# Attention and a mixture of experts on one core: the order in which units of V are projected in the first steps

## The edit

The list of units by step is cut in another way: step 2 projects units 5 and 6 in place of unit 5, step 3 unit 7 in place of 6, and step 4 unit 8 in place of 7 and 8. TensorE, ScalarE, VectorE and `bank_plan` all take their order from this list. No instruction is added or taken away.

```diff
     if k < 5:
-        return ((2, 3), (4,), (5,), (6,), (7, 8))[k]
+        return ((2, 3), (4,), (5, 6), (7,), (8,))[k]
     return (k + 4,)
```

## The program it belongs to

```python
def proj(W, bias):
    y = jnp.tanh(states @ W + bias)
    return y.reshape(b, s, h, d).transpose(0, 2, 1, 3)
q, k, v = (proj(Wq, bq), proj(Wk, bk), proj(Wv, bv))
alpha = jnp.einsum('bhqd,bhkd->bhqk', q, k) / jnp.sqrt(jnp.float32(d))
alpha = jnp.where(causal, alpha, jnp.finfo(jnp.float32).min)
ctx = jnp.einsum('bhqk,bhkd->bhqd', jax.nn.softmax(alpha, axis=-1), v)
x = layernorm(x + jnp.tanh(ctx @ Wo + bo))
# then: each token goes to the expert with the largest affinity, and a last layernorm
```

## Where the time went without the edit

| | before |
|---|---|
| time, median of 3 | 305.65 us (305.32 to 306.34) |
| profiled execution, its time / its span | 305.14 / 303.0 us |
| TensorE matmuls busy | 276.5 us (91%) |
| VectorE busy | 227.2 us (75%) |
| ScalarE busy | 228.3 us (75%) |
| granted TensorE clock, mean | 0.986 |

### Profiler output for the unedited kernel

The page is one execution under the profiler, slowest core; times in us unless marked ns, Lnnn a source line. Parts: engine busy times, 40 slices in busy tenths (PEclk is TensorE's granted clock), DMA queues, the critical chain, the costliest instruction groups (busy, mean ns, idle before and its releaser), DMA issues.

```text
span 303.0 us, 7423 instructions
## 1 busy us (share of the span) xinstructions
PE 276.5 (91%) x2808; PEld 232.1 (77%) x2808; DVE 227.2 (75%) x575; ACT 228.3 (75%) x429; POOL 105.7 (35%) x140
## 2 busy tenths in 40 slices
PE   7989899999999999999999999998797849999970
PEld 7658678787887788788778888886686649999960
DVE  1789976776678997868899786689886615979880
ACT  4499787878888788888878888986865419888860
POOL 6033211312432421454342145424207500546552
PEclk9999999999999999999999999999999979999996
DMA  6769999980000000000000000000001064666510
GB/s 192 229 173 346 313 272 273 275 195 2 2 1 2 2 0 3 11 10 11 11 0 2 2 10 11 11 9 2 1 2 38 28 193 143 204 206 208 185 32 1
DMA packets 31719, 27.37 MB, mean 90 GB/s; under 512 B 1771, under 2 KB 25270, under 8 KB 31684
## 3 DMA queue, kind: packets, MB, share of 16 engines
q1 hardware_dynamic: 29828, 24.48, 29.2%
q0 software_dynamic: 1248, 2.14, 2.2%
q10 hardware_dynamic: 608, 0.28, 0.4%
HBM read 9.46 MB, written 11.78 MB: 70 GB/s over the span
## 4 chain that ended last, share of the span: by engine, by line
PE 72%; DVE 12%; ACT 7%; issue 4%; POOL 2%; DMA 1%; POOLq 0%; DVEq 0%; ACTq 0%
PE ps_work L1001 8%; PE ps_scores L1055 7%; PE ps_scores L1254 7%; PE ps_work L1002 6%; PE ps_work L1003 6%; PE ps_scores L1049 5%; PE ps_work L996 4%; PE ps_ctx L1084 4%; PE ps_ctx L1086 3%; PE ps_ctx L1085 3%; PE ps_scores L1265 3%; PE ps_proj L1265 3%; DVE p_lo L678 3%; PE ps_work L1037 2%; PE ps_proj L1001 2%
## 5 line engine op out<-in xcount | busy, mean ns | idle before, releaser
L417 POOL TENSOR_SCALAR_AFFINE_SELECT probs<-probs 128x512 f32<-128x512 f32 x64 | 46.7, 751 | 131.9 <-ACT probs L496 131.8
L496 ACT ACTIVATE probs<-ps_scores,log_factor 128x1024 f32<-128x1024 f32 x64 | 54.2, 899 | 15.6 <-PE ps_scores L1049 15.4
L678 DVE TENSOR_TENSOR p_lo<-probs,p_hi 128x1024 f16<-128x1024 f32 x64 | 58.7, 959 | 3.6 <-ACT p_hi L503 3.6
L503 ACT CAST p_hi<-probs 128x1024 f16<-128x1024 f32 x64 | 50.2, 837 | 0.2 <-POOL probs L417 0.2
L1055 PE MATMUL ps_scores<-w2T 64*128 64x256 f32 x256 | 50.2, 390 | 0.0
L1049 PEld LDWEIGHTS ps_scores<-w2T 64*128 64x128 f32 x256 | 35.6, 187 | 13.1 <-issue 11.6
L1084 PEld LDWEIGHTS ps_ctx<-v_hi,p_hi 128*128 128x128 f16 x384 | 34.7, 98 | 12.1 <-issue 8.4
L481 ACT ACTIVATE w2T<-ps_work,small 128x512 f32<-128x512 f32 x64 | 40.7, 693 | 2.5 <-PE ps_work L1003 2.4
L1049 PE MATMUL ps_scores<-w2T 64*128 64x128 f32 x256 | 42.0, 285 | 0.0
L1084 PE MATMUL ps_ctx<-v_hi,p_hi 128*128 128x65 f16 x384 | 38.4, 195 | 3.2 <-DVE p_lo L678 1.7
L1085 PE MATMUL ps_ctx<-v_lo,p_hi 128*128 128x64 f16 x384 | 38.2, 193 | 0.0
(11 more groups left out here) (185 smaller groups left out, 643.3 us busy)
## 6 DMA issues: line engine op xcount, KB each, us to landing
slots<-fill SPq DMA_DIRECT2D x4, 2244.0 KB, 21.1
w1n<-wb SPq DMA_DIRECT2D x23, 259.0 KB
w2n<-in_L_ffn_w_dram SPq DMA_DIRECT2D x1, 2048.0 KB, 15.1
w2n<-slots SPq DMA_DIRECT2D x19, 66.0 KB, 2.3
x_all<-in_L_attn_states_dram SPq DMA_DIRECT2D x1, 768.0 KB, 8.2
wb<-in_L_attn_Wq_dram SPq DMA_DIRECT2D x2, 256.0 KB, 3.8
wb<-in_L_attn_Wk_dram SPq DMA_DIRECT2D x2, 256.0 KB, 4.2
wb<-in_L_attn_Wv_dram SPq DMA_DIRECT2D x2, 256.0 KB, 4.4
```

Source lines behind the costliest of these rows:

```text
L417: pool.affine_select(out=v, in_=v, compare_op=ALU.is_ge, fill=0.0, base=0, pattern=[[0, 4], [1, P]], channel_multiplier=-1).then_inc(probs ...
L496: act.activation(probs[:, g % 2, cols], ps[:, cols], ACT.Exp, scale=DH ** -0.5, bias=log_factor[:]).then_inc(exp_done, 1)
L503: act.copy(p_hi[:, g % 2, cols], probs[:, g % 2, cols]).then_inc(p_hi_ready, 1)
L678: dve.tensor_tensor(p_lo[:, g % 2, cols], probs[:, g % 2, cols], p_hi[:, g % 2, cols], ALU.subtract).then_inc(probs_ready, 1)
```

## Timing with the edit

The edit hardly moved the run time (+0.42%).

| | before | after |
|---|---|---|
| time, median of 6 | 305.92 us (305.32 to 306.36) | 307.56 us (305.75 to 308.03) |
| ratio after / before | | 1.0042, 95% interval 1.0023 to 1.0061 |
| profiled execution, its time / its span | 305.14 / 303.0 us | 307.11 / 305.0 us |
| granted TensorE clock, mean | 0.986 | 0.981 |

A forecast was written before the change was run, and what follows sets the result against it. TensorE was taken to bound these steps, save for three waits on VectorE; 2.56 us lost less 2.2 us won, or 0.35 us more, gave 306.0 us, with 305.2 to 306.9 us in 8 of 10 cases.

The forecast's parts named there:

- The new wait: Step 2: unit 6 waits for cT_lo of context 0, starting at 33.35 us instead of 30.79 us, 2.56 us lost.
- The old waits: Steps 3 and 4: three waits of TensorE on VectorE, 0.9, 0.6 and 0.7 us, together 2.2 us, should go.
- The sum of the new wait and the old ones: Steps 2 to 4 on TensorE: 2.56 us lost less 2.2 us won, given as 0.35 us more.
- TensorE carries that to the end: From step 4 to the kernel's end: the 0.35 us more stays as it is, giving 306.0 us, no change.
- The strongest way to the other side: Later exp and p_lo bring back waits ahead of contexts and V, 1.3 us: 307.3 us; slower by over 0.3%: chance 0.18.

## Afterwards

### Why the forecast of no change was wrong

The kernel got slower, 307.56 us against 305.92 us (ratio 1.0042, 1.0023 to 1.0061), where 306.0 us and no change had been forecast. **The main cause: the second unit of V in step 2 makes TensorE idle for 2.29 us, and behind that its clock can fall from 2.4 to 1.2 GHz; the half-speed stretch costs 1.6 us.** One profile of the changed kernel shows the fall (a run of 307.11 us), one does not (305.66 us). By their times 13 of its 18 runs, at 306.79 to 309.03 us, go with the first and five, at 305.66 to 305.77 us, with the second; these groups are inferred, as only two runs were profiled.

- *The new wait was forecast rightly.* The second unit of a step takes the PSUM bank that the step's transposed context holds until VectorE has written cT_lo, its low part. Unit 6, the second one of step 2, was to start at 33.35 us, 2.56 us late; it started at 33.26 us, 2.46 us late. VectorE, the engine that ends the wait, is busy for 2.33 of the 2.40 us from 30.9 to 33.3 us.
- *The old waits went, as forecast.* TensorE's waits on VectorE ahead of the first projection of step 3 (0.9 us), ahead of the contexts of step 3 (0.6 us lost) and ahead of the second unit of step 4 (0.7 us lost) are not in the profile after. That the second unit brings its wait with it was shown by moving it to step 3 alone: the wait came back there with 0.47 us idle, and the kernel took 305.54 us, the same as before.
- *The sum of the new wait and the old ones, 0.35 us more, was right for the order of the work.* In a run of the changed kernel whose clock stayed up, step 5 began 0.34 us later than before, counted from the first projection; with the wait filled by idle multiplications it was 0.39 us.
- *The step that failed: "TensorE carries that to the end", that is, nothing but the 0.35 us would be added.* The sum took TensorE after the idle stretch for as fast as TensorE before it. In the profile after, the granted clock is 0.50 from 33.9 to 37.2 us, matmuls of 0.40 us take 0.63 us, and step 5 begins 1.95 us later than before: 0.34 us for the order and 1.61 us for the clock. A sum of waits has no term for this.
- *The strongest way to the other side, 307.3 us, came near in time by luck.* It had the old waits ahead of contexts and V come back. None did.

That the clock is the cause was shown by filling the wait with idle multiplications, with the order of units unchanged and unit 6 starting when it did: the clock stayed at 1.00, step 5 began 1.56 us earlier, and 12 runs lay between 305.65 and 306.99 us, where 11 of the changed kernel's 18 runs are above that, up to 309.03 us. In the whole time the gain is less sharp: the filled kernel's ratio to before is 1.0021 (1.0008 to 1.0034), the changed kernel's 1.0042 (1.0023 to 1.0061), and these intervals overlap. That the idle stretch would do the same in the old order of units was not shown by a profile: with that wait put into the old order five of ten runs took 307.3 to 309.0 us, and with it filled none was above 307.32 us, but the one profile of the unfilled wait kept its clock, and the filled median (306.74 us) is not below the unfilled (306.45 us). Cutting the wait to 1.17 us, by moving 1.2 us of VectorE's work behind the instruction waited for, made the changed kernel slightly faster than the kernel before: 305.16 us, ratio 0.998 (0.9967 to 0.9993).

What stays open: filled, the changed kernel still has a median of 306.62 us, 0.86 us above the kernel before on the same chip, of which the order explains 0.34 to 0.39 us. Its runs fall into a lower group (four at 305.65 to 306.01 us) and an upper one (eight at 306.59 to 306.99 us), as those of before do (20 of 35 up to 305.86 us, 15 at 306.00 to 306.60 us). A profile from the upper group has a lower granted clock from 232 to 258 us (0.80 against 0.93), behind the attention. The kernel with the second unit in step 3, no slower than before, has a profile with the same 0.80, from a run of 306.39 us, so this seems to belong to a spread that these kernels have anyway. Whether eight of twelve against 15 of 35 is more than chance, these runs don't tell.

### What to carry to other kernels

Gathering several short waits of TensorE into one long one is not neutral, though the sums agree: idle times of 0.9, 0.4 and 0.5 us had left the clock alone here, one of 1.17 us did so too, and one of 2.29 us brought it down in one of three profiles, for another 1.6 us, and by the times in most runs of the changed kernel. Where a long wait can't be avoided, cut it at the engine that ends it, or fill it; and read the granted clock behind every long idle stretch before adding up. When runs of one kernel fall into groups, look at a profile from each group, since a single one may show either.

### What the runs showed of the hardware

The same idle stretch does not always bring the clock down. With 2.29 us of idle time at the end of step 2, unfilled, it fell in one profile (305.0 us span) and stayed at 1.00 in two (303.3 and 303.6 us). In these two TensorE had also been fast sooner at the start: the first four transposes took 0.60 us together, 1.06 us in the other. The column of the granted clock reads 1.00 there in all three, so this rests on the durations alone:

```profile
5.14 0.60 PE L1009 MATMUL ps_proj<-ident,x_all 128*128 128x128 f32 x4
```

```profile
5.29 1.06 PE L1009 MATMUL ps_proj<-ident,x_all 128*128 128x128 f32 x4
```

So whether the wait brings the clock down may hang on the same thing as the moment at which TensorE becomes fast at the start; three profiles don't prove it. The Trainium skill, "TensorE: Matmul & The Clock Gate", Part 1, says that the monitor behind the clock looks at windows of time that do not begin with the kernel, so that the point of change moves from run to run. The traces agree as far as they go: Q's first projection began at 8.02 us in the run of the changed kernel that kept its clock through the wait, and at 8.63 us in the one that did not.
